# Attention in a soft-MoE kernel: per-head products as 64x64 tiles, norms in column tiles, two passes on GpSimd

### What does this kernel compute?

```python
xn = layernorm(x)                                   # x: (8, 512, 256)
q, k, v = split(xn @ w_qkv.T)                       # 16 heads of 16
dots = q @ k.T                                      # per head, 512 x 512
norm = sqrt(sum(dots * dots, axis=-1))
attn = dots / maximum(norm, 1e-12) * norm_g + norm_b
x = x + layernorm(concat(attn @ v) @ w_out.T + b_out)
# soft mixture of experts:
y = rmsnorm(layernorm(x)) * gamma;  sn = rmsnorm(slot_embeds) * slot_gamma
logits = y @ sn.T                                   # 8 experts x 128 slots
slots = y.T @ softmax(logits, over tokens)
eo = gelu(slots @ w1 + b1) @ w2 + b2                # 256 -> 1024 -> 256
x = x + layernorm(softmax(logits, over slots) @ eo)
```

### What was edited?

G·q and V·q are each made from 64x64 tiles, as the masked blocks of the two halves of the partitions don't mix: for each h two tiles for G and two for V, with the V tiles crosswise (the halves of the value columns are swapped in the weights, and so are the rows of w_out). V·q now comes out with channels on the partitions, in banks 6 and 7. The norms are made by four column tiles of 32 at once per h, then transposed, clamped and inverted; ScalarE takes the root and spreads each value over its 16 channels, and eight transposes bring that to the layout of the output, which VectorE then scales in place. The transposes of the output are gone. GpSimd takes over the halving of xn (from ScalarE) and the rest of xT (from VectorE). The orders on ScalarE and VectorE around them are changed, the rounding of the slots moves from between the batches to the last one, and x of a batch is loaded ahead of the store of x2.

```diff
+                    sp.wait_ge(x2_ready, (b - 3) * NT)
+                    load_x(b)
                     store_x2(b - 4)
-                    load_x(b)
...
+            def halve_xn(b):
+                pool.wait_ge(xn_hi, b + 1)
+                nc.gpsimd.tensor_scalar(xn_half[:, :, 0:D], xn_r[:, 0, :, 0:D].bitcast(F32), 0.5, 1.0, ALU.mult, ALU.mult)\
+                    .then_inc(xn_halved, 1)
+            def rest_of_xT(b):
+                pool.wait_ge(xT_hi, b + 1)
+                nc.gpsimd.tensor_tensor(xT_r[:, 1], xT[:, b % 2], xT_r[:, 0].bitcast(F32), ALU.subtract)\
+                    .then_inc(xT_split, 1)
...
+            rest_of_xT(2)
             for b in range(3, B):
                 keep_stats(b)
+                halve_xn(b)
+                rest_of_xT(b)
+                if b == 3:
+                    pool.wait_ge(se_loaded, 64)
+                    for h in range(HALVES):
+                        scale_slots(h)
...
-            def gram_times_q(b, first, second):
+            def heads_times_q(b, first):
 
                 pe.wait_ge(heads_ready, b + 1)
                 if not first:
-                    pe.wait_ge(oT_split, b * KD)
+                    pe.wait_ge(proj_ready, b)
+                alone(pe)
                 for h in range(KD):
-                    last = pe.matmul(bank[4 + h][:, :], heads[:, h, 0, :], qT[:, h, :], start=True, stop=True)
-                last.then_inc(gq_in_psum, 1)
-            def outputs(b, first):
...
-            def norms(b, begin=0, end=NT, sums=None):
+                    for n in range(2):
+                        for row in (0, PAIR):
+                            col = row if n == 0 else PAIR - row
+                            last = pe.matmul(bank[4 + 2 * n + h][col:col + PAIR, :],
+                                             heads[row:row + PAIR, h, n, col:col + PAIR], qT[row:row + PAIR, h, :],
+                                             start=True, stop=True, tile_position=(row, col), skip_group_check=True)
+                    last.then_inc(gq_in_psum, 1)
+            def norms(b, sums=None):
 
                 pe.wait_ge(qGq_ready, b + 1)
                 if sums is not None:
                     pe.wait_ge(vb_kept, sums)
...
-            def transpose_o(b):
...
+                for h in range(KD):
+                    for t in range(NT):
+                        last = pe.matmul(bank[3][t * QUAD:(t + 1) * QUAD, 0:P], head_sel[:, h * QUAD:(h + 1) * QUAD],
+                                         qGq[:, h, t * P:(t + 1) * P], start=(h == 0), stop=(h == KD - 1),
+                                         tile_position=(0, t * QUAD), skip_group_check=True)
+                last.then_inc(norm_in_psum, 1)
+            def transpose_norms(b, first=False):
+                pe.wait_ge(norm_steps, b * NORM_STEPS + 1)
+                if not first:
+                    pe.wait_ge(norm_clamped, b)
+                pe.transpose(bank[3][:, P:2 * P], norm_t[:], ident[:]).then_inc(norm_in_psum, 1)
+            def spread_norms(b, h):
+                pe.wait_ge(norm_steps, b * NORM_STEPS + 2 + h)
+                for t in range(NT):
+                    last = pe.transpose(bank[4 + h][:, t * P:(t + 1) * P], qGq[:, h, t * P:(t + 1) * P], ident[:])
+                last.then_inc(inv_in_psum, 1)
 
             def projection(b):
-                pe.wait_ge(oT_split, b * KD + 1)
                 pe.wait_ge(wout_split, 1)
-                steps = [(h, i, j) for h in range(KD) for i, j in PASSES]
-                for t in range(NT):
-                    for n, (h, i, j) in enumerate(steps):
-                        if t == 0 and n == len(PASSES):
-                            pe.wait_ge(oT_split, b * KD + KD)
-                        last = pe.matmul(bank[6 + t // 2][:, (t % 2) * D:(t % 2 + 1) * D],
-                                         oT_r[:, i, h, t * P:(t + 1) * P], wout_r[:, j, h, :],
-                                         start=(n == 0), stop=(n == len(steps) - 1))
+                for h in range(KD):
+                    pe.wait_ge(oT_split, b * KD + h + 1)
+                    for t in range(NT):
+                        for n, (i, j) in enumerate(PASSES):
+                            last = pe.matmul(bank[6 + t // 2][:, (t % 2) * D:(t % 2 + 1) * D],
+                                             oT_r[:, i, h, t * P:(t + 1) * P], wout_r[:, j, h, :],
+                                             start=(h == 0 and n == 0 and t % 2 == 0),
+                                             stop=(h == KD - 1 and n == len(PASSES) - 1), skip_group_check=True)
                 last.then_inc(proj_in_psum, 1)
...
                 if back:
-                    gram_times_q(b - 1, first_back, second_back)
+                    heads_times_q(b - 1, first_back)
                 if symmetric(b):
                     transpose_gram(b)
                 if back:
-                    outputs(b - 1, first_back)
-                    norms(b - 1, 0, NT // 2, None if odd and not is_batch(b, 1) else sums_through(b - 1, True, it))
-                queries(b, odd, it, 0)
-                if back:
-                    norms(b - 1, NT // 2, NT)
+                    queries(b, odd, it, 0, end=3)
+                    norms(b - 1, None if odd and not is_batch(b, 1) else sums_through(b - 1, True, it))
+                    queries(b, odd, it, 0, 3)
+                    transpose_norms(b - 1, first_back)
+                    queries(b, odd, it, 1, end=3)
+                    if odd:
+                        value_sums(b)
+                else:
+                    queries(b, odd, it, 0)
                 gram_times_k(b)
                 if back:
-                    if odd:
-                        value_sums(b)
-                    queries(b, odd, it, 1, end=3)
-                    transpose_o(b - 1)
+                    for h in range(KD):
+                        spread_norms(b - 1, h)
                     queries(b, odd, it, 1, 3)
                 else:
                     queries(b, odd, it, 1)
...
-            def root_norm(b):
-                sc.wait_ge(norm_clamped, b + 1)
-                act_fn(nrm[:], nrm[:], ACT.Sqrt, bias=zero_col[:]).then_inc(norm_rooted, 1)
-            def round_oT(b, first, odd, it=0):
...
+            def keep_norms(b):
+                sc.wait_ge(norm_in_psum, 2 * b + 1)
+                act_fn(norm_t[:], bank[3][:, 0:P], ACT.Copy).then_inc(norm_steps, 1)
+            def keep_o(b, h, first):
                 if not first:
-                    sc.wait_ge(proj_in_psum, b)
-                sc.wait_ge(vb_kept, sums_through(b + 1 if not odd and not first else b, True, it))
-                for h in range(KD):
-                    sc.wait_ge(oT_in_psum, b * KD + h + 1)
-                    alone(sc)
-                    act_fn(oT_r[:, 0, h, :], bank[4 + h][:, :], ACT.Identity, bias=vb[:, int(odd), h:h + 1])\
-                        .then_inc(oT_hi, 1)
+                    sc.wait_ge(oT_split, (b - 1) * KD + h + 1)
+                sc.wait_ge(gq_in_psum, b * KD + h + 1)
+                act_fn(o_n[:, h, :], bank[6 + h][:, :], ACT.Copy).then_inc(o_kept, 1)
+            def root_norm(b, h):
+                sc.wait_ge(norm_inverted, b + 1)
+                alone(sc)
+                act_fn(qGq[:, h, :].rearrange("p (a c) -> p a c", a=NT * HPT),
+                       nrm[:, h * NT * HPT:(h + 1) * NT * HPT].unsqueeze(2).to_broadcast([P, NT * HPT, P // HPT]),
+                       ACT.Sqrt, bias=zero_col[:]).then_inc(norm_steps, 1)
+            def round_oT(b, first, odd, it, h):
+                if h == 0:
+                    if not first:
+                        sc.wait_ge(proj_in_psum, b)
+                    sc.wait_ge(vb_kept, sums_through(b + 1 if not odd and not first else b, True, it))
+                sc.wait_ge(o_scaled, b * KD + h + 1)
+                alone(sc)
+                act_fn(oT_r[:, 0, h, :], o_n[:, h, :], ACT.Identity, bias=vb[:, int(odd), h:h + 1])\
+                    .then_inc(oT_hi, 1)
...
             def times_q(b):
-                dve.wait_ge(gq_in_psum, b + 1)
                 for h in range(KD):
+                    dve.wait_ge(gq_in_psum, b * KD + h + 1)
+                    alone(dve)
                     last = v.tensor_tensor(qGq[:, h, :], bank[4 + h][:, :], qT[:, h, :], ALU.mult)
                 last.then_inc(qGq_ready, 1)
 
             def clamp_norm(b):
 
-                dve.wait_ge(norm_in_psum, b + 1)
+                dve.wait_ge(norm_in_psum, 2 * b + 2)
                 dve.wait_ge(x_mean_kept, b + 1)
                 alone(dve)
-                v.tensor_tensor(nrm[:].rearrange("p (t h) -> p t h", t=NT),
-                                bank[3][:, 0:NT * KD * HPT].rearrange("p (t h) -> p t h", t=NT),
-                                norm_floor[:, ds(b * NT, NT)].unsqueeze(2).to_broadcast([P, NT, KD * HPT]), ALU.max)\
+                v.tensor_tensor(nrm[:].rearrange("p (h t c) -> p t h c", h=KD, t=NT),
```

(215 more changed lines are left out.)

35 lines of the change are left out of this document (9 added, 26 removed).

### What did one profiled run look like?

The page is one execution under the profiler, slowest core; times in us unless marked ns, Lnnn a source line. Parts: engine busy times, 40 slices in busy tenths (PEclk is TensorE's granted clock), DMA queues, the critical chain, the costliest instruction groups (busy, mean ns, idle before and its releaser), DMA issues.

```text
span 815.9 us, 16587 instructions
## 1 busy us (share of the span) xinstructions
PE 807.2 (99%) x5186; PEld 719.5 (88%) x5186; DVE 695.4 (85%) x1349; ACT 629.5 (77%) x1269; POOL 175.9 (22%) x231
## 2 busy tenths in 40 slices
PE   8999999999999999999999999999999999999997
PEld 7988889888788888887989999999999999999997
DVE  8799989799989989988958888888988889487776
ACT  5577677657777887789668888989898888777775
POOL 0320000033223433452420414141413132000000
PEclk9999999999999999999999999999999999999999
DMA  9422231102223252225003020110202020376893
GB/s 297 158 78 79 89 117 32 48 27 92 103 104 116 91 206 91 78 91 196 24 1 104 1 74 31 46 57 13 90 0 103 0 103 0 104 249 201 275 299 110
DMA packets 55299, 81.16 MB, mean 99 GB/s; under 512 B 3408, under 2 KB 34000, under 8 KB 55120
## 3 DMA queue, kind: packets, MB, share of 16 engines
q1 hardware_dynamic: 55248, 80.53, 29.1%
HBM read 55.35 MB, written 25.17 MB: 99 GB/s over the span
## 4 chain that ended last, share of the span: by engine, by line
PE 91%; DVE 5%; ACT 2%; issue 1%; DMA 1%; SPq 0%; DVEq 0%; ACTq 0%
PE bank L1195 22%; PE bank L1239 17%; PE bank L1304 11%; PE bank L1057 10%; PE bank L1082 10%; PE bank L1066 3%; PE bank L1187 3%; PE bank L926 2%; PE bank L982 2%; PE bank L959 1%; PE bank L854 1%; PE bank L947 1%; PE bank L937 1%; PE bank L876 1%; PE bank L887 1%
## 5 line engine op out<-in xcount | busy, mean ns | idle before, releaser
L1195 PEld LDWEIGHTS bank<-w_r,act_r 128*128 128x128 f32 x1536 | 199.3, 190 | 11.3 <-issue 0.7
L1195 PE MATMUL bank<-w_r,act_r 128*128 128x256 f32 x1536 | 202.7, 282 | 0.0
L1082 PE MATMUL bank<-disp_r,y_r 128*128 128x512 f32 x384 | 103.2, 405 | 0.5 <-DVE disp_r L2351 0.2
L1057 PE MATMUL bank<-yT_r,snT 128*128 128x512 f32 x384 | 100.3, 397 | 0.0
L2563 DVE TENSOR_TENSOR act_r<-act,act_r 128x512 fp32r<-128x512 f32 x112 | 83.1, 748 | 19.2 <-ACT act_r L1766 19.2
L1304 PE MATMUL bank<-eo_r,comb_r 128*128 128x258 f32 x768 | 92.1, 282 | 0.0
L1304 PEld LDWEIGHTS bank<-eo_r,comb_r 128*128 128x128 f32 x768 | 92.0, 189 | 0.0
L1239 PE MATMUL bank<-snT,w_op 128*128 128x512 f32 x336 | 87.7, 395 | 0.2 <-DVE act L2557 0.2
L1057 PEld LDWEIGHTS bank<-yT_r,snT 128*128 128x128 f32 x384 | 71.6, 188 | 16.4 <-issue 0.5
L1082 PEld LDWEIGHTS bank<-disp_r,y_r 128*128 128x128 f32 x384 | 67.7, 189 | 12.9 <-DVE disp_r L2351 0.8
L1766 ACT ACTIVATE act_r<-act 128x512 fp32r<-128x512 f32 x112 | 70.9, 633 | 10.1
(11 more groups left out here) (235 smaller groups left out, 1645.6 us busy)
## 6 DMA issues: line engine op xcount, KB each, us to landing
combine_scratch<-comb SPq DMA_DIRECT2D x64, 256.0 KB, 2.0
stage<-in_w SPq DMA_DIRECT2D x16, 1024.0 KB, 5.2
stage<-combine_scratch SPq DMA_DIRECT2D x4, 2048.0 KB, 9.1
snT<-combine_scratch SPq DMA_DIRECT2D x4, 2048.0 KB, 9.4
slots_eo<-in_x_t SPq DMA_DIRECT2D x8, 512.0 KB, 6.3
x_scratch<-stage SPq DMA_DIRECT2D x8, 512.0 KB, 3.2
x<-x_scratch SPq DMA_DIRECT2D x8, 512.0 KB, 4.0
x_d<-x_scratch SPq DMA_DIRECT2D x8, 512.0 KB, 9.4
```

The source lines that it names most:

```text
L1057: last = pe.matmul(bank[m % 2][:, :], snT[:, i, k, m * S:(m + 1) * S], yT_r[:, j, k, :], start=(n == 0), stop=(n == len(steps) - 1))
L1082: last = pe.matmul(bank[4 + k][:, :], y_r[:, i, t, k * P:(k + 1) * P], disp_r[h][:, j, t, :], start=(n == 0), stop=(n == len(fill_steps) - 1))
L1195: done = pe.matmul(bank[BH + 2 * f + c // 2][:, (c % 2) * D:(c % 2 + 1) * D], act_r[:, tile, a, c * S:(c + 1) * S], w2_r[:, w, j, :], star ...
```

### How long did it take before?

| | before |
|---|---|
| time, median of 3 runs | 817.11 us (816.9 to 817.38) |
| span of the profiled execution | 815.9 us |
| TensorE matmuls (PE) busy | 807.2 us, 99% |
| VectorE (DVE) busy | 695.4 us, 85% |
| ScalarE (ACT) busy | 629.5 us, 77% |
| GpSimd (POOL) busy | 175.9 us, 22% |
| chain that ended last | PE 91%, DVE 5%, ACT 2% |

### What was expected?

The prediction took the attention stage, roughly the first 150 us, as the bound, with TensorE busy throughout. About 1.6 us won in each of seven to eight periods made 12 us, giving 805 us, range 797 to 815 us.

### What happened to the run time?

New time over old: 1.0143, so slower.

The changed kernel takes 829.96 us (median, 825.76 to 830.94) against 817.25 us (816.9 to 818.09) for the kernel before: a ratio of 1.0143, with a 95% interval of 1.0118 to 1.0168. It is 12.7 us slower, where 12 us faster was forecast. The profiled execution has a span of 827.2 us, against 815.9 us.

The account below looks back on a forecast made before the run.

Parts of the forecast that it names:

- The step that failed: Attention stage: TensorE loses 3.2 us per batch, VectorE is next, at most 2.9 us can be won, about 1.6 expected.
- What TensorE was to save: Attention stage, eight batches: TensorE's work on G·q, V·q, norms and transposes of o falls from 54.9 to 28.9 us.
- The rival by which they would not: Attention stage: 64x64 tiles don't overlap, 60.2 us for 30.6 removed, end near 838 us; slower by over 0.2%: chance 0.12.
- The norms: TensorE, attention stage: 128 instructions of about 0.12 us kept, four column tiles at once, 3.9 us instead of 15.4.
- the nine transposes: TensorE, attention stage: nine transposes a batch at 0.14 us, 10.0 us in all.
- the four groups: TensorE, attention stage: G·q, V·q, norms and transposes of o, 54.9 us over eight batches, to become 28.9.
- VectorE's 15 us: Attention stage: VectorE loses one pass of 1.2 to 1.5 us a batch and keeps about 15 us.
- What a period was to gain: Attention stage: about 1.6 us won in each of seven to eight periods, 12 us in all.
- GpSimd's passes: Attention stage: GpSimd needs about 3.8 us for the pass taken from VectorE; its halving precedes the next Gram matrix.

### Why was the prediction wrong?

The prediction said that the attention stage gives back 1.6 us in each of seven to eight periods and that the kernel ends at 805 us. It came to 829.96 us.

**The main cause: the store of x2 became late, and its single buffer held up VectorE and TensorE.** x2 is a batch after the residual add; it is finished in the buffer that VectorE's keep_proj fills with the next projection, and it is stored from there. The change puts the last quarter of the residual add behind the second scale of o, and the 512 KB load of x ahead of x2's store. keep_proj then waited for the transfer: 11.2 us in four waits between 40 and 140 us and 3.2 us in a fifth in the last back, where it never waited before. TensorE stood idle 9.7 us ahead of the 64x64 tiles of these five batches. With the last quarter put forward alone the kernel took 819.04 us instead of 829.96: 10.9 of the 12.7 us lost. No wait for the store and no pause ahead of the tiles was left. With the store put ahead of the load alone it took 822.38 us, and 6.4 of the 14.4 us of waits were left. With both it took 818.66 us, as with the first alone, so both act through the same wait. It explains most of the slowdown, but not the whole miss: without it the kernel is still 14 us above the forecast 805 us, and the terms below say where that gain stayed.

**The step that failed** is the one that took the path from busy times only: TensorE has 3.2 us less to do per batch, VectorE is next and keeps about 15 us, so about 1.6 us of each period is won. It put the two reorderings, of the residual add and of the transfers, at nothing, without a reason, though both are part of the change. Before the change the store went out 10.2 us ahead of the end of the next projection (100.37 and 110.55 us), after which its buffer is overwritten. After the change it went out 2.0 us ahead (91.15 and 93.16 us), and it needs 4.6 us to land.

**What TensorE was to save** held for the tiles and was over-sized as a whole. Two full-array products of 512 columns and eight of 128 became eight 64x64 tiles that take 1.95 us a batch, where 1.9 us was forecast and G·q and V·q took 3.8 us. So the four tiles of one half do run at once. The rival by which they would not, with 838 us (836 by its own terms), is out as a cause, although the time came out on its side. The Trainium skill, in "TensorE: Matmul & The Clock Gate", Part 3, says that tiles at different row and column positions overlap, with a few nanoseconds between their starts; the trace agrees on the overlap, as sixteen tile instructions of 512 columns took 1.95 us where four full-array ones of as many columns took 1.88. The norms took 5.2 us in all (3.9 forecast) and the nine transposes 10.9 us (10.0 forecast). With the residual add put forward, the four groups make 31.5 us, for 54.9 before and 28.9 forecast. But TensorE's whole busy time fell by only 15.2 us (807.2 to 792.0), and its idle time rose from 8.7 to 24.0 us: it is busy 15.5 us of a period of 16.3, where it was busy for all of 17.4. VectorE's 15 us were right (14.9 in that period), but neither engine is busy throughout.

**What a period was to gain** came near once the wait was gone, but was over-sized. With the residual add put forward, three successive periods took 16.3, 16.6 and 16.2 us, against 17.4, 18.0 and 17.4 before: 1.2 us each, for a forecast of 1.6. It was forecast for seven to eight periods, and the others didn't give it. In that kernel's trace the tiles of batch 6 started at 124.16 us, against 129.69 for G·q before: 5.5 us ahead after six periods. Those of batch 7 started at 144.78 against 146.88, 2.1 us ahead. The last group of instructions that fills the slots started at 370.5 us in both: nothing was left.

- The last period, from batch 6 to batch 7, grew to 20.6 us from 17.2: the rounding of both halves of the slots now lies in it, and TensorE waits 0.9 us for the norms, 1.4 us for a rest that VectorE makes (gk_r) and 1.5 us for the first y.
- The period from 56 to 75 us took 18.9 us, as long as before (18.8). GpSimd's scaling of the slots came to lie beside VectorE's residual add, as shown below, and TensorE waited 2.15 us for the norms.
- In the last back, the back of batch 7 beside the first logits, TensorE waits 1.7 us for the norms spread over their channels, as ScalarE loads its table for the root there. From the tiles of batch 7 to the last filling the kernel takes 225.7 us, against 223.6 before: this takes the last 2.1 us. With the order of ScalarE and VectorE in the last back restored the kernel took 826.0 us alone, 4.0 us less than the changed kernel, though single executions of the two overlap. With the early residual add besides it took 817.85 us, only 1.2 us less than without, and 225.0 us for that stretch, as another wait of 2.2 us opened.

So the trace places the missing gain: a lead of 5.5 us stood after six periods, 3.4 us of it went in the seventh and 2.1 in the last back. Only the order of the last back was tested by a run; the causes named for the other two are read from the trace.

**GpSimd's passes**, named as a risk to the gain, were not the cause. The rest of xT took 2.4 us there, less than the 3.8 us worked out from the 512-wide row, and TensorE's queries never waited for its result. Back on VectorE, with the early residual add, it made the kernel slower, 820.83 us against 819.04. The halving of xn was not put back alone. VectorE's rest of xn, which starts while GpSimd halves xn, took 1.53 us instead of 1.22, so the halving may cost some of the gain; how much stays open.

### What carries over to other kernels?

When a change shortens a period or moves a last write, follow each single buffer around the loop: last write, issue, transfer, next overwrite. A wait that doesn't exist in the old trace can become the path, and the busy shares of the engines don't show it coming; the slack between issue and reuse does (here 10.2 us before and 2.0 us after, for a transfer of 4.6 us). A reorder that is a detail of the diff deserves its own line in the sum. So do table loads on an engine that mixes functions of different tables, and instructions that slow each other when they run side by side on two engines.

### What did the runs show that was not expected?

**Two engines on the same memory.** With the residual add put forward, GpSimd scales the slots from 56.85 us on, and VectorE's instructions beside it are three to four times longer (order of time; the usual lengths are 0.48 and 0.68 us):

```profile
56.85 6.33 POOL L753 TENSOR_TENSOR slots_eo<-slots_eo 128x512 f32<-128x512 f32 x4
...
59.99 1.81 DVE L2245 SCALAR_TENSOR_TENSOR stage<-stage,rstd,slots_eo 128x256 f32<-128x256 f32 x1 [0.21 <-DVE rstd L2241]
61.73 2.00 DVE L2153 TENSOR_TENSOR gram_r<-gram,gram_r 128x512 fp32r<-128x512 f32 x1
```

VectorE's instructions with an input in PSUM, where TensorE's results lie, kept their 0.68 to 0.69 us beside it. TensorE then waited 2.15 us for the norms. The kernel before had the same: beside that scaling, from 37 us on, VectorE's rest of xT took 2.65 us instead of 1.23. The Trainium skill says in the "GPSIMD Engine Reference", Key points, that GpSimd shares its interfaces to SBUF (the on-chip buffer) with VectorE and contends with its instructions of two SBUF inputs; the trace agrees, as both slow ones have two and those that read PSUM at most one.

**Table loads.** In the changed kernel, with roots and exponentials woven in the last back, ScalarE loads its tables five times between 150 and 190 us, where the kernel before did it once:

```profile
162.81 1.28 ACT L1474 ACT_TABLE_LOAD   x1 [0.56 <-DVE nrm L2209]
164.11 1.33 ACT L1474 ACTIVATE qGq<-nrm,zero_col 128x512 f32<-128x512 f32 x2
...
165.65 1.28 ACT L1654 ACT_TABLE_LOAD   x1
```

**A short pause can cost more than its length.** After the wait in the last back the tiles took 2.95 us instead of 1.95 at a granted clock of 0.65, so that a pause of 1.96 us ahead of them cost TensorE about 3 us. After three pauses of 1.8 to 1.9 us in other batches the tiles kept their 1.95 us; what decides between the two was not found. The four executions of the changed kernel took 825.76 to 830.94 us, and the longer ones have the lower mean granted clock (0.997 to 0.993; 1.000 in the profiled execution of the kernel before).
